# A mixture-of-experts tower: the table of the experts worked out among the router's last steps

**Trace summary.** One profiled execution on the slowest core, in us unless ns is written; L12 is line 12 of the kernel. 1 busy time (PEld: TensorE's weight loads), 2 busy tenths in 40 slices (PEclk: granted clock), 3 DMA queues, 4 the chain that ended last, 5 costly groups with the idle time before them and its releaser, 6 DMA issues.

```text
span 771.6 us, 18229 instructions
## 1 busy us (share of the span) xinstructions
PE 642.3 (83%) x4372; PEld 531.1 (69%) x4373; DVE 448.4 (58%) x1611; ACT 301.3 (39%) x634; POOL 427.4 (55%) x495
## 2 busy tenths in 40 slices
PE   5788879999987787777633999999999999996585
PEld 4576656777775676665522887888887888885453
DVE  2655538888864877887742444544454545554474
ACT  0012145565553766566501333333333333332022
POOL 2455536666660577777770355555555555556243
PEclk9899999999986979999856999999999999999699
DMA  9566517665542344342222577686666665553894
GB/s 313 195 208 221 179 60 188 167 155 142 144 134 91 93 131 135 123 130 96 104 103 75 171 220 231 182 258 185 214 217 208 199 184 164 163 164 103 285 408 172
DMA packets 85816, 133.36 MB, mean 173 GB/s; under 512 B 13584, under 2 KB 65040, under 8 KB 85776
## 3 DMA queue, kind: packets, MB, share of 16 engines
q1 hardware_dynamic: 64560, 88.96, 39.4%
q0 software_dynamic: 13440, 36.83, 12.9%
q10 hardware_dynamic: 7776, 7.08, 2.7%
HBM read 134.21 MB, written 54.83 MB: 245 GB/s over the span
## 4 chain that ended last, share of the span: by engine, by line
PE 33%; issue 22%; SPq 16%; POOL 13%; DVE 6%; DMA 4%; ACT 3%; ACTq 1%; POOLq 0%; DVEq 0%
PE bank L1271 10%; PE bank L1287 5%; SPq L420 4%; SPq L428 4%; SPq L103 3%; PE bank L1081 3%; POOL shared L503 3%; POOL dispatched_rows L523 3%; POOL rs L474 3%; PE bank L1249 3%; PE bank L1215 3%; DMA xe<-dispatched_rows 2%; ACT dsp L645 2%; PE bank L1185 2%; POOL sc L511 1%
## 5 line engine op out<-in xcount | busy, mean ns | idle before, releaser
L533 POOL DMA_INDIRECT expert_rows<-shared,ids x172 | 164.9, 958 | 145.4 <-DVE shared L1040 114.5
L1271 PE MATMUL bank<-shared,pr 128*128 x688 | 163.5, 381 | 0.0
L1271 PEld LDWEIGHTS bank<-shared,pr 128*128 128x128 f32 x688 | 124.7, 191 | 13.6
L1030 DVE TENSOR_SCALAR kept_ids<-xe,lowest,cst 128x1 uint32<-128x1 uint32 x172 | 39.1, 269 | 157.1 <-ACT pr L660 138.9
L523 POOL DMA_INDIRECT dispatched_rows<-dsp,desti x108 | 106.7, 988 | 31.8 <-issue 30.9
L474 POOL TENSOR_TENSOR rs<-ve,minus_half 128x1 f32<-128x1 f32 x72 | 49.7, 691 | 113.8 <-DVE ve L727 112.2
L654 ACT ACTIVATE pr<-bank 128x512 f32<-128x512 f32 x86 | 51.3, 597 | 106.1 <-PE bank L1249 106.0
L1287 PE MATMUL bank<-shared,pr 128*128 x344 | 88.4, 380 | 0.0
L660 ACT ACTIVATE pr<-bank 128x256 f32<-128x256 f32 x86 | 32.9, 383 | 99.1 <-PE bank L1271 99.1
L1249 PE MATMUL bank<-cst,xe 128*128 128x128 f32 x344 | 53.2, 278 | 17.6 <-DMA xe<-dispatched_rows 17.6
L1249 PEld LDWEIGHTS bank<-cst,xe 128*128 128x128 f32 x344 | 42.5, 143 | 29.6 <-issue 13.2
(11 more groups left out here) (168 smaller groups left out, 1204.3 us busy)
## 6 DMA issues: line engine op xcount, KB each, us to landing
shared<-w_moe SPq DMA_DIRECT2D x172, 384.0 KB
xe<-dispatched_rows SPq DMA_DIRECT2D x172, 129.0 KB
shared<-expert_rows SPq DMA_DIRECT2D x18, 768.0 KB, 5.6
dispatched_rows<-xe SPq DMA_DIRECT2D x65, 129.0 KB, 2.9
shared<-patches_t SPq DMA_DIRECT2D x18, 384.0 KB, 3.3
shared<-patches SPq DMA_DIRECT2D x18, 384.0 KB, 4.0
shared<-v_rows SPq DMA_DIRECT2D x96, 72.0 KB
expert_rows<-shared,ids POOLq DMA_INDIRECT x172
```

The source lines that it names most:

```text
L533: pool.indirect_dma_start(ys, bass.IndirectOffsetOnAxis(ap=ids2[:, u, i:i + 1], axis=0), ye[:, u, i, :], None).then_inc(y_sent[u], 16)
L1271: last = pe.matmul(banks[2 + u % 2][:, i * 2 * INTER:(i + 1) * 2 * INTER], xeT[:, u % 2, i, c, :], w[:, c * 2 * INTER:(c + 1) * 2 * INTER] ...
```

**Starting point.**

- median of 3 runs: 772.35 us (768.05 to 773.41)
- the profiled execution, its span: 773.39 us, 771.6 us
- busy share PE, DVE, ACT, POOL: 83%, 58%, 39%, 55%
- router's steps of the last tile, table, first rows: about 385 to 419 us of the span
- landing of a send after its issue at 387.60 us (chain of waits): 2.44 us
- granted clock in 40 slices of 19.3 us: 9899999999986979999856999999999999999699

**Computes.**

```python
h = tok(x)                                        # layernorm, 768 -> 256 matmul, layernorm
h = layernorm(h + attention(h))                   # 16 heads, causal, with decay
# ffn(h), for all T = 2304 tokens:
shared = silu(x @ sg_w.T) * (x @ su_w.T) @ sd_w.T
scores = sigmoid(x @ gate_w.T) + gate_bias        # 64 experts in 8 groups
# the 4 best groups by their best expert; of their experts the 6 best
topk_w, topk_i = top_k(scores * mask, 6)
topk_w = topk_w / (topk_w.sum(-1) + 1e-8)
routed[t] = sum over chosen e of topk_w * (silu(x @ eg[e].T) * (x @ eu[e].T)) @ ed[e].T
h = layernorm(h + shared + routed)
```

**Patch.** VectorE's table is cut into three functions that do nothing but at the last tile and are put into the router's walk: two at the turn of the last tile's places, on both sides of `finish_rows`, and one a turn later, behind the second last tile's `shared_add`. TensorE's small matmuls for it move into its walk too, ahead of the last `shared_down`. SyncE issues the first block's weights, waits for the sends, then the first block's rows, and then weights and rows of blocks 1 and 2 in turn.

```diff
@@ SyncE
             first = [entries(nc, ENG.SP, table_rows(s)) for s in range(AHEAD)]
-            for s in range(AHEAD):
-                load_weights(s, 0, s, first[s])
+            load_weights(0, 0, 0, first[0])
             sp.wait_ge(S["pads_out"], 16 * (EXPERTS + 1))
             for u in range(2):
                 sp.wait_ge(rows_sent[u], 16 * TOPK * (TILES // 2))
-            for s in range(AHEAD):
+            load_rows(0, 0, 0, first[0])
+            for s in range(1, AHEAD):
+                load_weights(s, 0, s, first[s])
                 load_rows(s, 0, s, first[s])
@@ VectorE (the 29 + 6 steps keep their text and are only indented into three functions)
-            walk(dve, TILES, [..., (count, 4), (group_index, 3), (shared_add, 6), (group_equal, 3), ...,
-                              (place_sum, 4), (top_sum, 3), (top_equal, 3), (top_eps, 3), (finish_rows, 4), (choose, 3), (top_inverse, 3)])
+            def table_tiles(t, n, u):
+                if not isinstance(t, int) or t < TILES - 1:
+                    return
+                dve.wait_ge(S["counted"], TILES)
                 then(dve.tensor_scalar(tiles, cnt, float(P - 1), None, ALU.add))
...
                 then(dve.tensor_tensor(rows, live, each(cnt), ALU.mult))
+            def table_columns(t, n, u):
+                if not isinstance(t, int) or t < TILES - 1:
+                    return
                 then(dve.tensor_reduce(experts, past, AX.X, ALU.add))
...
                 then(dve.tensor_scalar(tcol[:, T_SKIP, :], short, -1.0, None, ALU.mult))
                 dve.sem_inc(S["values_set"], 1)
+            def table_rows_out(t, n, u):
+                if not isinstance(t, int) or t < TILES - 1:
+                    return
                 dve.wait_ge(S["rows_mm"], 1)
                 for k in range(T_COLS // 2):
                     then(dve.tensor_copy(table[:, :].rearrange("a (n c) -> a c n", c=T_COLS)[:, 2 * k:2 * k + 2, :],
                                          banks[k][0:1, :].rearrange("a (c n) -> a c n", c=2)))
...
                 dve.sem_inc(S["slots_set"], 1)
+            walk(dve, TILES, [..., (count, 4), (group_index, 3), (shared_add, 6), (table_rows_out, 5), (group_equal, 3), ...,
+                              (place_sum, 4), (top_sum, 3), (top_equal, 3), (top_eps, 3), (table_tiles, 4), (finish_rows, 4), (table_columns, 4), (choose, 3), (top_inverse, 3)])
@@ TensorE
-            walk(pe, TILES, [(rank, 4), (turn_h2, 2), (turn_a, 0), (shared_down, 5), (gate, 2), (project, 0), (shared_up, 3)])
-            pe.wait_ge(S["h2T_out"], TILES)
+            def table_turn(t, n, u):
+                if not isinstance(t, int) or t < TILES - 1:
+                    return
+                for done in ("aT_out", "r_sum", "h2T_out"):
+                    pe.wait_ge(S[done], TILES)
+                pe.wait_ge(S["values_set"], 1)
+                for k in range(T_COLS):
+                    for b in range(2):
+                        pe.matmul(banks[k // 2][0:1, (k % 2 * 2 + b) * P:(k % 2 * 2 + b + 1) * P], tcol[:, k, b:b + 1], ident, start=True, stop=True)
+                for b in range(2):
+                    last = pe.matmul(banks[2][:, b * P:(b + 1) * P], tcol[:, T_SKIP, b:b + 1].to_broadcast([P, P]), ident, start=True, stop=True)
+                last.then_inc(S["rows_mm"], 1)
+            walk(pe, TILES, [(rank, 4), (turn_h2, 2), (turn_a, 0), (shared_down, 5), (gate, 2), (project, 0), (shared_up, 3), (table_turn, 4)])
             pe.wait_ge(S["gate_sig"], TILES)
             pe.wait_ge(S["counted"], TILES)
-            pe.wait_ge(S["values_set"], 1)
-            for k in range(T_COLS):
...
-            last.then_inc(S["rows_mm"], 1)
             pe.wait_ge(S["sh_act"], TILES)
             pe.wait_ge(S["sh_added"], TILES)
             pe.wait_ge(S["slots_set"], 1)
```

More of the change, by code:

```diff
@@ L975, in _ @@
             numbers = number.rearrange("p (b a) -> p b a", a=1).to_broadcast([P, 2, EXPERTS])
[L976 to L1019, removed]
@@ L1020, in _ @@
-            dve.sem_inc(S["slots_set"], 1)
+            def table_tiles(t, n, u):
+                if not isinstance(t, int) or t < TILES - 1:
+                    return
+                dve.wait_ge(S["counted"], TILES)
+                then(dve.tensor_scalar(tiles, cnt, float(P - 1), None, ALU.add))
+                then(dve.tensor_copy(tbi[:, :], tiles))
+                then(dve.tensor_scalar(tbi[:, :], tbi[:, :], 7, None, ALU.arith_shift_right))
+                then(dve.tensor_copy(tiles, tbi[:, :]))
+                then(dve.tensor_tensor_scan(until, tiles, tiles, 0.0, ALU.add, ALU.bypass))
+                then(dve.tensor_scalar(empty, tiles, 0.0, float(SPARE), ALU.is_equal, ALU.mult))
+                then(dve.tensor_tensor(start, until, tiles, ALU.subtract))
+                then(dve.tensor_tensor(begin, start, empty, ALU.add))
+                then(dve.tensor_tensor(past, each(until), numbers, ALU.is_le))
+                then(dve.tensor_tensor(begun, each(begin), numbers, ALU.is_le))
+                then(dve.tensor_tensor(first, each(begin), numbers, ALU.is_equal))
+                then(dve.tensor_tensor(before, past, each(tiles), ALU.mult))
+                then(dve.tensor_tensor(live, begun, past, ALU.is_gt))
+                then(dve.tensor_tensor(rows, live, each(cnt), ALU.mult))
@@ new lines, in table_columns @@
+            def table_columns(t, n, u):
+                if not isinstance(t, int) or t < TILES - 1:
+                    return
+                then(dve.tensor_reduce(experts, past, AX.X, ALU.add))
+                then(dve.tensor_reduce(tcol[:, T_SLOT, :], begun, AX.X, ALU.add))
+                then(dve.tensor_reduce(tcol[:, T_LOAD, :], first, AX.X, ALU.add))
+                then(dve.tensor_reduce(done, before, AX.X, ALU.add))
+                then(dve.tensor_reduce(valid, rows, AX.X, ALU.add))
+                then(dve.tensor_scalar(tcol[:, T_EXPERT, :], experts, float(EXPERTS - 1), None, ALU.min))
+                then(dve.tensor_tensor(taken, number, done, ALU.subtract))
+                then(dve.tensor_scalar(taken, taken, float(P), None, ALU.mult))
+                then(dve.tensor_tensor(tcol[:, T_SKIP, :], valid, taken, ALU.subtract))
+                then(dve.tensor_scalar(short, tcol[:, T_SKIP, :], float(P), 0.0, ALU.subtract, ALU.min))
+                then(dve.tensor_scalar(base, experts, float(CAP), float(P), ALU.mult, ALU.add))
+                then(dve.tensor_tensor(off, taken, base, ALU.add))
+                then(dve.tensor_tensor(off, off, short, ALU.add))
+                then(dve.tensor_scalar(tcol[:, T_OFF, :], off, 0.0, float(SPARE), ALU.max, ALU.min))
+                then(dve.tensor_scalar(tcol[:, T_SKIP, :], short, -1.0, None, ALU.mult))
+                dve.sem_inc(S["values_set"], 1)
@@ new lines, in table_rows_out @@
+            def table_rows_out(t, n, u):
+                if not isinstance(t, int) or t < TILES - 1:
+                    return
+                dve.wait_ge(S["rows_mm"], 1)
+                for k in range(T_COLS // 2):
+                    then(dve.tensor_copy(table[:, :].rearrange("a (n c) -> a c n", c=T_COLS)[:, 2 * k:2 * k + 2, :],
+                                         banks[k][0:1, :].rearrange("a (c n) -> a c n", c=2)))
+                slots = table[:, :].rearrange("a (n c) -> a n c", c=T_COLS)[:, :, T_SLOT]
+                then(dve.tensor_scalar(slots, slots, W_SLOTS - 1, None, ALU.bitwise_and))
+                for k, lag in enumerate((UP, DOWN)):
+                    then(dve.tensor_copy(slot_row[:, 4 * lag:4 * (lag + BLOCKS)].rearrange("a (s n) -> a s n", n=4)[:, :, 2 * k:2 * k + 2],
+                                         slots[:, 0:2 * BLOCKS].rearrange("a (s n) -> a s n", n=2)))
+                then(dve.scalar_tensor_tensor(
+                    out=lowest[:, :].rearrange("p (a k) -> p a k", k=SPARES), in0=banks[2][:, 0:2 * P].rearrange("p (a k) -> p a k", k=SPARES),
+                    scalar=number[:, 0:1], in1=const["spare"].rearrange("p (a k) -> p a k", a=1).to_broadcast([P, 2 * P // SPARES, SPARES]),
+                    op0=ALU.is_gt, op1=ALU.mult))
+                dve.sem_inc(S["slots_set"], 1)
@@ new lines, in _ @@
+            dve.wait_ge(S["counts_start"], 1)
+            dve.wait_ge(S["ids_made"], 1)
+            walk(dve, TILES, [(r_sum, 1), (add_bias, 3), (r_start, 1), (group_max, 3), (r_aggr, 1), (group_top, 3), (r_eps, 1),
+                              (count, 4), (group_index, 3), (shared_add, 6), (table_rows_out, 5), (group_equal, 3), (place_all, 4), (group_mask, 3),
+                              (r_norm, 1), (mask_scores, 3), (place_chosen, 4), (top, 3), (shared_multiply, 4), (top_index, 3),
+                              (place_sum, 4), (top_sum, 3), (top_equal, 3), (top_eps, 3), (table_tiles, 4), (finish_rows, 4), (table_columns, 4), (choose, 3), (top_inverse, 3)])
```

**Outcome.** The edit saved 0.76% of the run time.

The changed kernel takes 766.48 us (median of 22 runs, 763.38 to 774.57); the kernel before takes 773.23 us in the same rounds (767.52 to 776.99). The ratio is 0.9924, with a 95% interval of 0.9903 to 0.9944: about 6 us faster by the ratio (4.3 to 7.5), 6.75 by the medians.

What follows compares the result with a forecast made beforehand. The prediction took one serial chain between router and experts, with PE idle, as the bound. 6.0 us from the table plus about 1 from SyncE's order made 7 us (0.9%), giving 765.4 us, range 761 to 769.5.

Steps and rivals of the forecast that it cites:

- the table's place: VectorE between router and experts: table starts near 387.0 us, behind the sum of places, and ends at 403.2, 6.0 us earlier.
- one serial chain: Between router and experts: table, small matmuls, table, SyncE's issues, first rows; PE mostly idle, so cuts should reach the end.
- Its reason: VectorE: the table's first half covers the wait that ended at 390.16 us; only three row copies, about 0.4 us, add.
- The sends: POOL's queue: last send issued from 402.77 us, landing near 405.2 to 406, before SyncE reaches the first rows at 406.5.
- SyncE's reading of the table's entries: SyncE after the table's end: 2.1 us for the entries (409.18 to 411.25), before the first pair of weights.
- another 1.0 to 1.2 us: SyncE's issues: second block's rows follow two pairs of weights instead of three, so first expert matmuls start that much earlier.
- way to a slower kernel: Expert stage: clock dips in one or two more 19.3 us slices, 6.4 us each, ending at 778 us; no separate chance.

**Why the prediction was nearly right, and which term was not.**

The forecast was 765.4 us (761 to 769.5), a gain of 7 us out of 6 from the table's place and 1 from the new order in which SyncE issues the experts' first weights and rows; measured were 766.48 against 773.23, 6.75 us by the medians and 5.9 by the ratio (4.3 to 7.5).

The main cause is the table's place: VectorE works the table out among the router's last steps, so that it ends 5.96 us earlier after the router's last counts. With it alone and SyncE's old order kept, the kernel took 766.50 us (ratio to the kernel before 0.9912, interval 0.9883 to 0.9942), which is the whole effect; with SyncE's new order alone it took 772.62 (ratio 1.0002, interval 0.9980 to 1.0024), no gain that can be told from zero, though one of 1.1 us would still lie inside the interval.

- What bounds the kernel there. The forecast took the stretch from the router's last counts to the first expert matmuls as one serial chain that TensorE waits for, with an experts' stage behind it that moves as a whole. That held, but for the first two or three blocks. The experts run in blocks of two tiles, whose rows TensorE first turns (transposes); from the turn of block 3 to the end of the span it is 346.65 us before and 346.68 after. With 15 of the table's steps run twice, the table ended 3.62 us later after the counts, block 3 was turned 3.40 us later, and the kernel took 769.43 us, 2.95 more by the medians.
- The table. The forecast counted it as unchanged in length, begun about 2.1 us behind the counts, and 6.0 us earlier at its end. Measured: begun 2.0 us behind them, ended 5.96 us earlier. Its reason held too: the first half of the table covers the wait of the last tile's row copies for a send to land. With the table put behind that wait, but still ahead of the shared expert's last two adds, it ended 3.46 us later and the kernel took 769.10 us. So by the traces 3.46 us come from covered waiting, and the other 2.50 from no longer standing behind two adds and a group of matmuls that nothing needed yet; a send that lands 0.6 us earlier, as in the kernel before, would make them about even.
- The sends. The forecast had them landed before SyncE asks for the first rows. They were: the last is issued at 401.92 us and, by the 2.47 us of an earlier one, lands near 404.4, and SyncE issues the first rows at 405.61 without a wait. The slack there is only about 1 us: a send that lands as late as the slowest two of twelve, after 3.70 and 4.23 us, would about use it up. SyncE's reading of the table's entries took 2.4 us, 0.3 more than the forecast's 2.1.
- The term that was mis-sized is the forecast's "another 1.0 to 1.2 us" from SyncE's order, counted in full towards the end. The second block's rows did come earlier, by 1.12 us behind the table's end, though with some luck: in this trace 0.60 us came from the order, and 0.52 from rows that landed in 2.08 us in place of 2.60. But TensorE starts this stage at a granted clock of 0.50, the lower of its two levels (1.2 GHz, against 2.4), and the clock rose 4.7 us after the first turn in place of 3.6. The eight up matmuls of block 0 took 3.14 us in place of 2.59. At the turn of block 3 there was 0.57 us left of the 1.12, with the new order alone 0.49 of 1.28, and in a second trace of the changed kernel nothing; over five traces with the new order about 0.5 us is left, from none to 0.8. In the measured times the order alone gives nothing that can be told from zero, and a term of 1 us is within their noise: that it is too large rests on the traces.
- The clock. The forecast's way to a slower kernel was one or two more low slices of the clock within the experts' stage. It did not come: both traces show 1.00 from 425 to 700 us. The low slices that it was read from lie elsewhere: in the page before, those at 0.6 or less are near 231 to 251 us, 386 to 424 us (the stretch of table and first rows, with the lowest at 0.5) and 714 to 733 us.

Why the clock rises late is only partly settled. In both traces with the old order of weights and rows it rose 3.6 and 3.5 us after TensorE's first turn; in six with the new order after 4.7 to 6.6 us. The gap between the first two turns is not needed for it: with TensorE made to wait for both blocks' rows, so that it worked without one, the clock still rose 4.7 us after the first turn. The Trainium skill, "TensorE: Matmul & The Clock Gate", section "What's actually happening", says that the clock has just two levels, and that the number of matmuls that run at the lower one before the rise varies from run to run of the same kernel. The traces agree: 4.7 us in one of the changed kernel and 6.6 in the other. Whether the order has a part in it beside that scatter stays open with two traces against six.

**What to carry to other kernels.**

- Between two stages look for the engine that waits, and ask what its next stage needs first: of 7.7 us of small dependent steps on VectorE, whose inputs were ready, the first 4.0 us could fill a 3 us wait for a DMA, and all could pass two adds whose result nothing asked for yet. The order of instructions on one engine was the only thing in the way.
- Follow an earlier start to the first matmul at full clock, not to the first matmul: 1.1 us won at the low clock was about 0.5 two blocks on, and between none and 0.8 from trace to trace.
- When one link of a chain is shortened, compute the slack of the one beside it: here the sends, which a queue issues one in 1.27 us, now land about 1 us before they are asked for, so moving the table further forward would gain about 1 us at most (worked out, not run).

**What the runs showed of the hardware.**

- After some 10 to 12 us of idle time TensorE ran at a granted clock of 0.50 and rose to 1.00 between 3.5 and 6.6 us after its first turn, in eight traces of seven kernels that differ little.
- 29 dependent steps of VectorE on at most 128 elements a partition took 7.74 us (393.43 to 401.17 in the trace before); a step on 2 elements came 0.20 us after the one ahead of it, one on 128 elements 0.32. So 64 times the elements added 0.12 us to a step: the number of steps mattered more than their size.
- Small matmuls that turned the table's columns into rows took 4.1 us from first to last in one trace of the changed kernel and 4.7 in another, with a granted clock of 0.77 and 0.50 from 396 to 398 us.
- The same instruction stream ahead of the change reached the last counts between 383.1 and 386.7 us of the span, so stretches have to be counted from an event near the change.
